# First query weights on ScalarE's queue, and four dummy matmuls between the first two folds

## The edit

The load of the first query weights (`wa[0]`) is taken from SyncE's queue, where it stood third, and issued on ScalarE's queue, ahead of `line`. Between the folds of pairs 0 and 1 TensorE runs four dummy matmuls.

```diff
             sp.dma_start(wkvat[:, :, :], wkva).then_inc(wkva_loaded, 16)
             sp.dma_start(xt[:, :, :], xt_in).then_inc(xt_loaded, 16)
-            for s in range(A_SLOTS):
+            for s in range(1, A_SLOTS):
                 load_a(s)
...
             keep_busy(5, t_ps[0])
             fold_a(0)
+            keep_busy(4, t_ps[0])
             fold_a(1)
             pe.wait_ge(c_ready, 1)
...
+            act.dma_start(wa_raw[:, 0, :], wa[0]).then_inc(wa_loaded[0], 16)
             act.dma_start(line[:, :], line_in).then_inc(line_loaded, 16)
             act.wait_ge(xt_loaded, 16)
```

## The program it belongs to

```python
q = (hidden_states @ Wq.T).reshape(b, s, NH, D_Q).transpose(0, 2, 1, 3)
q_nope, q_pe = (q[..., :D_NOPE], q[..., D_NOPE:])
ckv = hidden_states @ Wkva.T
compressed_kv, k_pe = (ckv[..., :LORA], ckv[..., LORA:])
k_pe = k_pe.reshape(b, s, 1, D_ROPE).transpose(0, 2, 1, 3)
kv = _rms_norm(compressed_kv, kv_a_norm_weight) @ Wkvb.T
...
q_pe = q_pe * cos + _rotate_half(q_pe) * sin
k_pe = k_pe * cos + _rotate_half(k_pe) * sin
...
scores = jnp.einsum('bhqd,bhkd->bhqk', q_full, k_full) * SCALE
scores = jnp.where(causal, scores, jnp.finfo(scores.dtype).min)
attn = jax.nn.softmax(scores.astype(jnp.float32), axis=-1).astype(v.dtype)
out = jnp.einsum('bhqk,bhkd->bhqd', attn, v)
return out.transpose(0, 2, 1, 3).reshape(b, s, NH * D_V) @ Wo.T
...
x = _layernorm(x + attention(x))
x = _layernorm(x + (silu(x @ gate.T) * (x @ up.T)) @ down.T)
```

## The kernel as it stood

| | before |
|---|---|
| time, median of 2 runs | 87.47 us (87.29 to 87.64) |
| profiled execution, its own time | 87.44 us |
| its span on the slowest core | 85.7 us |
| TensorE matmuls busy | 77.7 us, 91% of the span |
| VectorE busy | 53.4 us, 62% |
| ScalarE busy | 44.4 us, 52% |
| GpSimd busy | 33.9 us, 40% |
| TensorE idle for the first query weights | 1.3 us, once |
| granted TensorE clock, by core | 0.987 to 1.000 |

### Its profile

One profiled execution on the slowest core, in us unless ns is written; L12 is line 12 of the kernel. 1 busy time (PEld: TensorE's weight loads), 2 busy tenths in 40 slices (PEclk: granted clock), 3 DMA queues, 4 the chain that ended last, 5 costly groups with the idle time before them and its releaser, 6 DMA issues.

```text
span 85.7 us, 1841 instructions; the slowest of 8 cores (84.5 to 85.7 us)
## 1 busy us (share of the span) xinstructions
PE 77.7 (91%) x632; PEld 70.6 (82%) x632; DVE 53.4 (62%) x190; ACT 44.4 (52%) x147; POOL 33.9 (40%) x70
## 2 busy tenths in 40 slices
PE   4994999999999999999999987999989999999900
PEld 4983999998978989799797954889959999999900
DVE  3437144654929769678596869654451798984560
ACT  4132354668497968859688698510111355641000
POOL 5005873072967290752506043002099980000220
PEclk9999999999999999999999999999999999999999
DMA  1979999999836531056222500600000000000011
GB/s 26 175 209 301 292 307 348 304 304 294 316 139 168 237 84 73 0 138 260 76 85 40 205 0 0 224 21 8 0 0 0 0 0 0 8 4 0 0 61 61
DMA packets 3755, 10.21 MB, mean 119 GB/s; under 512 B 417, under 2 KB 802, under 8 KB 3746
## 3 DMA queue, kind: packets, MB, share of 16 engines
q1 hardware_dynamic: 3744, 10.09, 38.2%
q10 hardware_dynamic: 2, 0.00, 0.0%
HBM read 9.83 MB, written 0.26 MB: 118 GB/s over the span
## 4 chain that ended last, share of the span: by engine, by line
PE 62%; ACT 11%; DVE 9%; DMA 8%; issue 4%; POOL 1%; SPq 1%; POOLq 1%
ACT prob L460 9%; DMA wa_raw<-wa_dram 8%; PE a_ps L262 5%; PE t_ps L298 5%; PE o_ps L313 4%; PE q_ps L248 4%; PE q_ps L246 4%; PE q_ps L247 4%; PE b_ps L323 3%; DVE prob L562 3%; PE s_ps L287 3%; PE s_ps L428 3%; PE t_ps L429 2%; PE s_ps L429 2%; PE t_ps L433 2%
## 5 line engine op out<-in xcount | busy, mean ns | idle before, releaser
L723 POOL TENSOR_SCALAR prob<-prob,rrow 128x128 f32<-128x128 f32 (+1 forms) x32 | 13.1, 425 | 20.6 <-DVE rrow L569 20.4
L460 ACT ACTIVATE prob<-prob,nmax 128x128 f32<-128x128 f32 (+1 forms) x32 | 14.2, 444 | 5.4 <-DVE nmax L562 5.4
L736 POOL TENSOR_TENSOR rstd<-vareps,mhalf 128x1 f32<-128x1 f32 x4 | 2.2, 550 | 20.6 <-DVE vareps L595 20.6
L562 DVE CUSTOM_DVE_ANT_0 prob<-s_ps,mask 128x128 f32<-128x128 f32 (+1 forms) x32 | 9.6, 354 | 0.2
L262 PE MATMUL a_ps<-wa_raw 128*128 128x64 f32 x56 | 7.1, 270 | 1.3 <-DMA wa_raw<-wa_dram 1.3
L262 PEld LDWEIGHTS a_ps<-wa_raw 128*128 128x128 f32 x56 | 6.9, 192 | 1.5 <-DMA wa_raw<-wa_dram 1.5
L246 PE MATMUL q_ps<-xt_hi,a_hi 128*128 128x256 f32 x28 | 8.0, 287 | 0.0
L248 PE MATMUL q_ps<-xt_hi,a_lo 128*128 128x256 f32 x28 | 7.9, 283 | 0.0
L247 PE MATMUL q_ps<-xt_lo,a_hi 128*128 128x256 f32 x28 | 7.9, 282 | 0.0
L298 PE MATMUL t_ps<-ident,prob 128*128 128x128 f32 x48 | 7.0, 282 | 0.0
L287 PE MATMUL s_ps<-kt,q 128*128 128x128 f32 x32 | 6.4, 281 | 0.1
(11 more groups left out here) (150 smaller groups left out, 237.9 us busy)
## 6 DMA issues: line engine op xcount, KB each, us to landing
wa_raw<-wa_dram SPq DMA_DIRECT2D x8, 448.0 KB, 7.5
ff_raw<-wff_dram SPq DMA_DIRECT2D x6, 512.0 KB, 4.6
wb_raw<-wb_dram SPq DMA_DIRECT2D x8, 320.0 KB, 4.3
xt<-xt_dram SPq DMA_DIRECT2D x1, 256.0 KB, 3.9
out_dram<-y SPq DMA_DIRECT2D x2, 128.0 KB, 1.7
wkvat<-wkva_dram SPq DMA_DIRECT2D x1, 128.0 KB, 2.5
line<-line_dram ACTq DMA_DIRECT2D x1, 0.8 KB
```

Source lines behind the costliest of these rows:

```text
L460: last = nc.scalar.activation(prob[:, i, h, cols], prob[:, i, h, cols], ACT.Exp, bias=nmax[:, i, h, t:t + 1], scale=-1.0, accum_out=rowsum ...
L562: last = nc.vector.tensor_tensor_reduce(out=prob[:, i, h, cols], in0=s_ps[h][:, cols], in1=mask[:, (1 - t) * P:2 * P], scale=-SCALE, scala ...
L723: last = nc.gpsimd.tensor_scalar(prob[:, i, h, cols], prob[:, i, h, cols], rrow[:, i, h, t:t + 1], 1.0, ALU.mult, ALU.mult)
```

## Expected

TensorE's fixed order until about 10 us was taken as the bound, idling for the first query weights. First fold 1.5 us later plus 0.7 us of dummies gave +2.2 us: 89.7 us, range 87.3 to 91.2.

## Timing with the edit

Run time went up by 4.2%.

The changed kernel takes 91.25 us (median of 11 executions, 90.72 to 91.72) against 87.66 us of the kernel before on the same chip. The ratio is 1.0417, with a 95% interval of 1.0389 to 1.0444: slower by about 3.7 us. The profiled execution took 90.45 us, with a span of 88.7 us on its slowest core, core 3. The profiled execution is the fastest on record of the changed kernel: its rows account for 3.0 of the 3.7 us. In the other executions the slowest core's span is 88.9 to 89.9 us, and no trace shows where they lose the rest.

A forecast was written before the change was run, and what follows sets the result against it.

The forecast's parts named there:

- The line lands late: Start, ScalarE's queue: cos/sin line behind 448 KB lands just after 5.6 us, not 2.06; key matmuls start at 7.9, not 5.16.
- From the key matmuls to the first fold: TensorE's early chain: 0.88 + 0.83 us, so the first fold starts at 9.6, 1.5 us later than 8.14.
- An idle TensorE might also drop to its slower level: TensorE's early wait: a possible lower clock, given no size in the sum and left to the upper bound.
- The four dummies add 0.7 us: Between the first two folds: four dummies take four fifths of 0.83, 0.7 us, before the second fold.
- The late input is hidden behind the late line: Before the key matmuls: the input lands at an estimated 6.5 to 7.8 us, hidden behind the line's chain reaching 7.9.
- The chain behind passes the delay on whole: After the second fold: the chain should pass on the whole sum of +2.2 us.
- The way to the other side: Line lands early, input holds near 5.05 us: first fold at 6.9, second at about 8.6, time 87.0 us.

## Afterwards

### Why the prediction was wrong

The prediction said slower, 89.7 us within 87.3 to 91.2; the kernel takes 91.25 us. The direction was right, and so was the late line as the start of the loss; the size was not: forecast were +2.2 us, measured about +3.7.

The main cause of the measured outcome: the 448 KB of query weights, issued on a second queue ahead of the small line and beside the input, delay both (on the slowest core to 5.55 and 8.04 us, from 2.06 and 5.05). TensorE stands idle for some 1.5 to 2.8 us on the cores in wait for the line, and then works on seven of eight cores at 1.2 GHz until about 10 to 12 us. On five of the seven the clock had not risen before the gap, and the gap put the rise off (the spread matmul right behind it took 1.01 us, not 0.59); on the other two it fell behind the gap. With nothing changed but enough dummies to keep TensorE busy through the idle stretch, the kernel took 89.71 us instead of 91.25. By the ratios to the kernel before, 1.0417 and 1.0215, about 1.8 of the 3.7 us are the lower clock, give or take 0.6 us; the other 1.9 us are what is left with the loads late and the clock up, partly the extra dummies' own length.

Step by step:

- The line lands late, at an estimated 5.6 us just after the weights, and the key matmuls start at 7.9 instead of 5.16: the numbers were right, the 5.6 by luck. On the slowest core the weights landed at about 6.5 us, 0.9 later than estimated, and the line at 5.55, a microsecond ahead of the weights that were issued before it; so loads of one queue did not land in the order of issue here, and two errors cancelled. Over the cores the line was there at 4.5 to 5.8 us, and the key matmuls started at 6.81 to 8.15 us, 8.15 on the slowest core.
- From the key matmuls to the first fold it is 0.88 + 0.83 us, so the first fold starts at 9.6: this is the step that failed. Both durations were taken at the upper level. On the slowest core the eight key matmuls took 2.05 us instead of 1.13, and the fold started at 10.98 us, 2.83 us after their start instead of the 1.71 of the sum, so this term was 1.1 us too small; on the one core whose clock was up, it started at 8.30, 1.49 us after their start.
- "An idle TensorE might also drop to its slower level, which I leave to the upper bound." Here the error was made: the lower level had no place in the sum. It was the common case and not the edge: seven of the eight cores of the profiled execution ran the key matmuls in 1.75 to 2.05 us. On the slowest core it was a drop, as the sentence has it; on five others it was a rise that did not come, which the prediction did not think of. Without this term the sum of 89.7 us was met, within 0.1 us, by the kernel whose idle time was filled; part of that closeness is chance, since the extra dummies also held some cores back.
- The four dummies add 0.7 us: too much, which hid a part of the missing clock term. With the dummies alone the kernel took 87.67 us, a ratio of 0.9982 (0.9942 to 1.0022). In the kernel before, the second fold waited for its weights on most cores, so the dummies ran in idle time. In the changed kernel, where the weights are there, they take 0.53 us of the chain; but from the start of the first fold to that of the second it is 1.37 us on the slowest core, against 1.13 before, so they lengthen it by only 0.24 us. No run takes them out of the changed kernel.
- The late input is hidden behind the late line: nearly true for the changed kernel, where on the slowest core the input landed at 8.04 us and the key matmuls started at 8.15, right behind the five dummies; but it is no minor wait. With the line issued ahead of the weights again, and the weights left on ScalarE's queue, the kernel stayed 3.6% slower than before (1.0361): TensorE then waited up to 3.06 us for the input, and the clock was low again. A late line alone, put behind the input with the weights left in their old place, cost 2.2% (1.0218). Either landing alone brings a loss, and the two do not add up.
- The chain behind passes the delay on whole: right in the execution that was traced; the key transposes are 2.98 us later, and the span of the slowest core 3.0 us longer. The median time grew by 0.7 us more than that, and no trace shows where.
- The way to the other side, a line that lands early and an input that holds near 5.05 us, did not come: with the weights on the second queue the line landed at 5.55 us on the slowest core instead of 2.06, and the input took 6.9 us from issue to landing instead of 3.9.

### What to carry to other kernels

A large load on another queue is not free bandwidth. Here 448 KB made the input, on the other queue, take 6.9 us instead of 3.9, and the small load issued behind them on their own queue landed at 4.5 to 5.8 us instead of about 2, though on some cores up to 1.8 us ahead of them. So look for what the first work on the critical engine needs, here 0.8 KB and 256 KB, and keep these ahead of everything else on both queues.

When a change makes TensorE wait early in a kernel, add the lower clock to the sum, above all where the clock may not have risen yet when the wait begins: take the durations of the work behind the gap from rows at 1.2 GHz, here 2.05 instead of 1.13 us for eight matmuls. Filling the gap with dummies is a quick test of that term, and where the landing can't be moved, part of a remedy; count them, because dummies that outlast the wait become the wait.

### What the runs showed of the hardware that was not expected

- The length of the idle time alone does not tell the level that follows. After 0.82 us of idle time one core ran the key matmuls in 1.91 us (with the line moved behind the input and nothing else), and after 1.68 us another ran them in 1.05 us (core 7 of the changed kernel). In the first case the rise from the lower level had not come yet when the gap began; in the kernel before, the five dummies after the spread matmul took 0.88 us on one core and 1.52 us on three others, so the rise comes at different times on the cores.
- The level can fall after the work has been resumed. On core 1 of the changed kernel the five dummies right after the gap of 2.78 us took 0.89 us, at the upper level, and the key matmuls behind them 1.75 us, with a granted clock of 0.52 from 8 to 10 us.
- The same load lands at very different times on the eight cores: the input at 5.45 to 8.04 us in the changed kernel, and already at 3.84 to 5.91 before. The time follows the slowest core, so the late end of such a range is the number to calculate with.
- A small load can land ahead of a large one that was issued before it on the same queue. In the changed kernel the line landed 0.6 to 1.8 us ahead of the weights on five cores, and within 0.2 us of them on the other three.
